# A program and its careful substitute in one block, with the flag's branch moved ahead of each engine's last work

## Chip, cores and metric

The kernel runs on the 8 cores of one Trainium2 chip, each with its own part of the target rows. The metric is the device time in microseconds of the slowest core.

## What is computed

One graph-attention layer over 4096 nodes of width 512, with a feed-forward part behind it and a last normalisation. Every core computes 512 of the 4096 target rows.

```python
hs, ht = layer_norm(x, ln1), layer_norm(h_target, ln1)      # then masked by nodemask
q, k, v = ht @ Wq + bq, hs @ Wk + bk, hs @ Wv + bv          # 8 heads of 64, q / sqrt(64)
logits  = where(adj != 0, q @ k.T, -1e30)
ht = ht + softmax(logits) @ v @ Wo + bo
ht = layer_norm(ht, ln2)
y  = ht + gelu(ht @ W1) @ W2                                # 512 -> 2048 -> 512
out = (x + y - mean) / sqrt(var + 1e-5)
```

## The kernel before

`program` writes two complete programs. The first, `fast`, computes everything under assumptions on the data's range (a shift of the exponentials that is taken from few scores, and a node mask that is one everywhere). Near its end the vector engine works out whether they held: `guard` looks at the denominators, `guard_over_partitions` writes 0 or 1 into the one-element tile `out_of_range`. The second, `attempt(..., careful=True)`, computes everything again in a safer way. It is written for all engines, but with the data of this case the flag is 0 and none of it is executed.

The two stand in two blocks. A block gives each of the five engines (SP, the DMA queue; POOL; ACT; DVE; PE, TensorE) an instruction stream of its own and closes with a barrier of all five: each engine drains and reports (`barrier_..._gather`), POOL collects the reports and releases them (`barrier_..._release`). The first block closes at the line that opens it, L2424, the second at L2447. At the start of the second block, `if_out_of_range` lets each engine load the flag from on-chip memory into a register (L2452) and jump over its careful program if it is 0 (L2453):

```python
def if_out_of_range(eng, work):
    flag = eng.value_load(scr["out_of_range"][0:1, 0:1], min_val=0, max_val=1)
    with eng.If(flag > 0):
        work(eng)
```

An engine's order of work is the order in which its function is written; only semaphores tie the engines together. In `fast`, the work goes by 8 chunks of 512 source nodes; for each, keys and values are projected, and 16 units (4 pairs of heads by 4 blocks of 128 sources) are scored, exponentiated, masked and multiplied by the values. Then come the output projection, a normalisation, and the feed-forward part over 16 blocks `f` of 128 hidden columns. There, for each f, ACT splits the weights into a high and POOL (L1602) into a low half, TensorE makes `up(f)` (L2384), ACT the activation (L1817) and its high half, DVE the low half of the activation (L2106), and TensorE `down(f, q)` (L2394) for four tiles of 128 rows, the last three f tile by tile. At f = 10 DVE writes the flag (L1999).

The end of each engine's stream, before the change:

- SP: `load_w12(2)`, `load_w12(3)`, then for each of four row tiles a wait for `out_ok` and the store (L1553), then a wait until all four have landed.
- POOL: the low halves of the weights for f = 0 to 15, then four inverse standard deviations (L1574), each when DVE has the variance.
- ACT: the activations of f = 15.
- DVE: the low halves for f = 0 to 15, then `total` and `result` for the four row tiles: residual, moments, normalisation.
- PE: `down` for the last three f.

Of the kernel before, what the change touches and what calls it, by code (L numbers as in the profile page):

```python
# [40 lines left out]
QT = CH // P  # L41
ST = N // P
PAIRS = H // 2
FT = F // P
# [1202 lines left out]
    return mem  # L1247


def fast(nc, io, scr, mem):  # L1250

    WEIGHTS = "QKV"
    W_HALF = (slice(0, KT // 2), slice(KT // 2, KT))
# [6 lines left out]
    def sem(name):  # L1260
        return nc.alloc_semaphore("f_" + name)
# [55 lines left out]
    def up_bank(f):  # L1317
# [1 line left out]

    mask_in, ln1_in, cols_in, late_in, adj_in, whole_x_in = (sem(n) for n in (  # L1320
        "mask_in", "ln1_in", "cols_in", "late_in", "adj_in", "whole_x_in"))
    ht_in, xt_in = ([sem(f"{n}{q}") for q in range(QT)] for n in ("ht_in", "xt_in"))
    z_in = [sem(f"z_in{i}") for i in range(HEAD_X)]
    w_in = [[sem(f"w{n}{half}_in") for half in range(2)] for n in WEIGHTS]
    raw_in = [sem(f"raw_in{i}") for i in range(4)]
    rank_dma = sem("rank_dma")

    ident_ok = sem("ident_ok")
# [29 lines left out]
    apart = [u for u in fill if u < UNITS and u % QT > 0]  # L1358
    first_both = place[fill[0][0][0]]
    together = {t: fill[u][0][-1] for u in fill for t in fill[u][0]}  # L1360

    add_at, adds = {}, 0
    for u, (p, m, j) in enumerate(units):
# [63 lines left out]
    def sync(sp):  # L1427
# [41 lines left out]
                sp.dma_start(rank_raw[at:at + 4], rank_raw[0:4]).then_inc(rank_dma, 16)  # L1469

        ht_rows = io["h_target"].rearrange("(q p) d -> q p d", p=P)
        sp.dma_start(ht[:, 0], ht_rows[0]).then_inc(ht_in[0], 16)
        for i, name in enumerate(("ln1_scale", "ln1_bias")):
            sp.dma_start(mem["rows"][0:1, i], io[name].unsqueeze(0)).then_inc(ln1_in, 16)
        for q in range(1, QT):
            sp.dma_start(ht[:, q], ht_rows[q]).then_inc(ht_in[q], 16)
        sp.dma_start(mem["cols"][:], io["cols"]).then_inc(cols_in, 16)
        load_w(0)
        sp.dma_start(x_first, io["x"][0:CH].rearrange("(q p) d -> p q d", p=P)).then_inc(whole_x_in, 16)
# [56 lines left out]
        w12_rows = io["w12"].rearrange("(g f p) n -> g p f n", p=P, g=4)  # L1536

        def load_w12(i):
            half = mem[f"w12_raw{i // 2}"]
            sp.dma_start(half[:, 4 * (i % 2):4 * (i % 2) + 4], w12_rows[i]).then_inc(raw_in[i], 16)  # L1540

        load_w12(0)
        load_w12(1)
# [4 lines left out]
        load_w12(2)  # L1548
        load_w12(3)
        out_rows = io["out"].rearrange("(q p) d -> q p d", p=P)  # L1550
        for q in range(QT):
            sp.wait_ge(out_ok, q + 1)
            sp.dma_start(out_rows[q], ht[:, q]).then_inc(out_done, 16)  # L1553
        sp.wait_ge(out_done, 16 * QT)

    def gpsimd(pool):
        pool.memset(ident[:], 0.0).then_inc(ident_ok, 1)
# [42 lines left out]
        for f in range(FT):  # L1600
            pool.wait_ge(f_hi_ok, f + 1)
            pool.tensor_tensor(w12[:, f % WR, 1], raw(f), w12[:, f % WR, 0].bitcast(F32), ALU.subtract).then_inc(f_lo_ok, 1)  # L1602
            if f == 1:
                for q in range(QT):
                    inverse_std(1, q)
        for q in range(QT):
            inverse_std(2, q)

    def weights_lo(eng, kind, half):

# [6 lines left out]
    def scalar(act):  # L1617
# [174 lines left out]

        act.activation(mem["warm"][:], nm[:, 0:1], ACT.Gelu_apprx_tanh)
        def split(f):
            act.wait_ge(raw_in[f // 4], 16)
            if f < WR:
                act.wait_ge(pv_ok, UNITS * NC)
            else:
                act.wait_ge(down_ok, down_count(f - WR))
            act.copy(w12[:, f % WR, 0], raw(f)).then_inc(f_hi_ok, 1)  # L1800
# [12 lines left out]
        for f in range(FT):  # L1813
            act.wait_ge(up_ok, f + 3)
            if f >= 2:
                act.wait_ge(g_lo_ok, f - 1)
            act.activation(g32[:, f % 2], up_bank(f), ACT.Gelu_apprx_tanh)  # L1817
            if f >= GR:
                act.wait_ge(down_ok, down_count(f - GR))
            act.activation(g_hi[:, f % GR], up_bank(f), ACT.Gelu_apprx_tanh).then_inc(gelu_ok, 1)  # L1820
            if f + 3 < FT:
                split(f + 3)

    def vector(dve):
        def moments(n, q):

            i = QT * n + q + 1
            dve.wait_ge(*(ht_in[q], 16) if n == 0 else (h1_ok if n == 1 else y_ok, q + 1))
            if n > 0:
                dve.wait_ge(mv_ok, i - QT)  # L1830
            dve.bn_stats(stats[:, q], ht[:, q]).then_inc(stats_ok, 1)  # L1831
            dve.wait_ge(stats_ok, i)
            dve.bn_aggr(mv[:, n % 2, q], stats[:, q]).then_inc(mv_ok, 1)
            dve.wait_ge(mv_ok, i)
            if n > 0:
                dve.wait_ge(rstd_ok, i - QT)
            dve.tensor_scalar(var_e[:, q:q + 1], mv[:, n % 2, q, 1:2], EPS, None, ALU.add).then_inc(var_ok, 1)
# [261 lines left out]
        take(("H", 2))  # L2099
        take(("H", 3))  # L2100

        for f in range(FT):
            dve.wait_ge(gelu_ok, f + 1)
            if f >= GR:
                dve.wait_ge(down_ok, down_count(f - GR))
            dve.tensor_tensor(g_lo[:, f % GR], g32[:, f % 2], g_hi[:, f % GR].bitcast(F32), ALU.subtract).then_inc(g_lo_ok, 1)  # L2106
            if f == 1:
                guard()
            if 5 <= f < 5 + QT:
                q = f - 5  # L2110
                if q == 0:
                    dve.wait_ge(whole_x_in, 32)
                dve.wait_ge(filled, place["H", q] + 1)
                dve.tensor_tensor(ht[:, q], ht[:, q], x_own[:, q], ALU.add).then_inc(hx_ok, 1)
            if f == 10:
                guard_over_partitions()
# [10 lines left out]
            dve.tensor_scalar(ht[:, q], ht[:, q], mv[:, 0, q, 0:1], rstd[:, q:q + 1],  # L2127
                              ALU.subtract, ALU.mult).then_inc(out_ok, 1)

        for q in range(QT):  # L2130
            total(q)
            if q > 0:
                result(q - 1)
        result(QT - 1)
        dve.wait_ge(guard_all, 3)

    def down_count(f, q=QT - 1):

# [4 lines left out]
    def tensor(pe):  # L2143
# [268 lines left out]
        for q in range(QT):  # L2412
            for f in range(FT - QMAJOR, FT):
                down(f, q)

    return {"sync": sync, "gpsimd": gpsimd, "scalar": scalar, "vector": vector, "tensor": tensor}


def program(nc, io):
    scr = {"top": nc.dram_tensor("scr_top", (PAIRS, 2 * T), F32, kind="Internal").ap(),  # L2420
           "cols": nc.dram_tensor("scr_cols", (2, P, 4 * QT), F32, kind="Internal").ap()}
    with ExitStack() as ctx:
        scr["out_of_range"] = ctx.enter_context(nc.sbuf_tensor("out_of_range", [1, 1], I32))
        with ExitStack() as first, nc.Block() as block:  # L2424
            engines = fast(nc, io, scr, fast_regions(first, nc))

            @block.sync
            def _(sp):
                engines["sync"](sp)

            @block.gpsimd
            def _(pool):
                engines["gpsimd"](pool)

            @block.scalar
            def _(act):
                engines["scalar"](act)

            @block.vector
            def _(dve):  # L2440
                engines["vector"](dve)

            @block.tensor
            def _(pe):
                engines["tensor"](pe)

        with ExitStack() as second, nc.Block() as block:  # L2447
            again = attempt(nc, io, scr, regions(second, nc), careful=True)

            def if_out_of_range(eng, work):  # L2450

                flag = eng.value_load(scr["out_of_range"][0:1, 0:1], min_val=0, max_val=1)  # L2452
                with eng.If(flag > 0):  # L2453
                    work(eng)

            @block.sync
            def _(sp):
                if_out_of_range(sp, again["sync"])

            @block.gpsimd  # L2460
            def _(pool):
                if_out_of_range(pool, again["gpsimd"])

            @block.scalar
            def _(act):
                if_out_of_range(act, again["scalar"])

            @block.vector
            def _(dve):
                if_out_of_range(dve, again["vector"])  # L2470

            @block.tensor
            def _(pe):
                if_out_of_range(pe, again["tensor"])


# [31 lines left out]
```

## Time and profile before

| what | value |
|---|---|
| median of three times | 607.79 us (606.96, 607.79, 609.17) |
| profiled execution: slowest core | core 7, 607.4 us |
| its span, first to last instruction | 607.4 us |
| spans of the 8 cores | 603.0 to 607.4 us |
| busy share of PE, DVE, ACT, POOL | 93%, 78%, 51%, 13% |
| chain that ended last | PE 84%, DVE 7%, ACT 4% |

An engine's span of work is not its sequencer's. The sequencer takes the instructions in order, waits for semaphores, branches, loads registers and issues DMAs; such instructions carry a q behind the engine's name (PE's sequencer stands as PEldq or PEq), and they do not count as busy. A DRAIN is the sequencer's wait until its engine has finished; COMPARE_BRANCH also is how a closing branch is recorded that first waits for a semaphore.

### The profile page before, as it was taken

To read this page: it belongs to the slowest core of one execution; us is meant where nothing else is said; L and a number is where in the kernel's file an instruction comes from. 1 tells how busy PE (TensorE), PEld (TensorE's weight loads), DVE (VectorE), ACT (ScalarE), POOL (GpSimd) and SP (SyncE) were. 2 spreads that over 40 slices of the span, in tenths; PEclk is the share of its full clock that TensorE was granted. 3 is DMA by queue.
4 is the path that set the end of the run, shared out by engine and by line. 5 is a ranking of instruction groups with operands and counts; after the bars stand their busy time and mean duration, and the time that the engine had idled before them with its cause. 6 is when DMAs were issued, how large, how long until landed. Compare 5 with 4: busy or idle time off the path is not lost.

```text
span 607.4 us, 9348 instructions; the slowest of 8 cores (603.0 to 607.4 us)
## 1 busy us (share of the span) xinstructions
PE 563.0 (93%) x3559; PEld 373.8 (62%) x3559; DVE 471.6 (78%) x560; ACT 307.9 (51%) x393; POOL 76.2 (13%) x60
## 2 busy tenths in 40 slices
PE   3898899999999999999999999999889978999992
PEld 1666457666656656666666566665344657888871
DVE  5867787699999989989999998887878686344434
ACT  2575445656565655656655665555456523333420
POOL 2320000000001001000100100000110124344411
PEclk9999999999999999999999999999878898999997
DMA  7852254323313313131331111210620136000002
GB/s 235 251 141 70 20 153 57 107 56 68 90 35 90 41 55 116 3 89 53 71 88 34 39 4 36 61 44 2 195 83 0 21 113 214 1 0 1 1 1 73
DMA packets 35789, 42.67 MB, mean 70 GB/s; under 512 B 17347, under 2 KB 17347, under 8 KB 35738
## 3 DMA queue, kind: packets, MB, share of 16 engines
q1 hardware_dynamic: 35738, 42.01, 25.8%
q8 instruction: 30, 0.49, 0.3%
q14 instruction: 21, 0.17, 0.1%
HBM read 40.72 MB, written 1.11 MB: 69 GB/s over the span
## 4 chain that ended last, share of the span: by engine, by line
PE 84%; DVE 7%; ACT 4%; issue 3%; DMA 0%; ACTq 0%; POOLq 0%; SPq 0%; POOL 0%; DVEq 0%
PE f_w_ps L2216 26%; PE f_acc_ps L2279 17%; PE f_s_ps L2268 16%; PE f_acc_ps L2384 8%; PE f_acc_ps L2394 3%; PE f_w_ps L2198 3%; PE f_s_ps L2394 3%; ACT f_prob L1772 2%; PE f_w_ps L2189 1%; DVE f_prob L1945 1%; PE f_w_ps L2293 1%; PE f_acc_ps L2321 1%; PE f_acc_ps L2237 1%; DVE f_stats L1831 1%; ACT f_prob L1776 1%
## 5 line engine op out<-in xcount | busy, mean ns | idle before, releaser
L1772 ACT ACTIVATE f_prob<-f_s_ps,f_top,f_x_scale 128x1024 f32<-128x1024 f32 x114 | 137.6, 1207 | 121.4 <-PE f_s_ps L2268 100.7
L1945 DVE TENSOR_TENSOR f_prob<-f_prob,f_edge 128x1024 f32<-128x1024 f32 x128 | 157.6, 1231 | 42.0 <-ACT f_prob L1772 34.7
L2216 PE MATMUL f_w_ps<-f_wkv,f_zt 64*128 64x512 f32 x768 | 180.6, 389 | 0.0
L2216 PE MATMUL f_w_ps<-f_zt,f_wkv 64*128 64x512 f32 x720 | 174.8, 389 | 0.0
L1964 DVE TENSOR_TENSOR f_sums<-f_sums,f_prob 128x1024 f32<-128x1024 f32 x120 | 149.0, 1242 | 4.2
L2216 PEld LDWEIGHTS f_w_ps<-f_zt,f_wkv 64*128 64x128 f32 x720 | 132.3, 184 | 16.9 <-DVE f_kst L1922 0.3
L2216 PEld LDWEIGHTS f_w_ps<-f_wkv,f_zt 64*128 64x128 f32 x768 | 136.7, 184 | 8.7
L2268 PE MATMUL f_s_ps<-f_q,f_kst 64*128 64x512 f32 x768 | 119.7, 413 | 11.5 <-ACT f_prob L1772 6.9
L2279 PE MATMUL f_acc_ps<-f_prob,f_v 128*64 128x512 f32 x512 | 130.1, 631 | 0.0
L2268 PEld LDWEIGHTS f_s_ps<-f_q,f_kst 64*128 64x128 f32 x768 | 69.6, 186 | 74.0 <-ACT f_prob L1772 27.6
L2279 PEld LDWEIGHTS f_acc_ps<-f_prob,f_v 128*64 128x64 f32 x512 | 32.3, 141 | 62.3 <-issue 56.4
L2106 DVE TENSOR_TENSOR f_hg<-f_prob,f_hg 128x512 fp32r<-128x512 f32 x16 | 28.1, 1759 | 47.0 <-ACT f_hg L1820 47.0
L2384 PE MATMUL f_acc_ps<-f_hg,f_w 128*128 128x512 f32 (+1 forms) x216 | 48.3, 378 | 3.6 <-DVE f_hg L1918 3.6
L1579 POOL TENSOR_TENSOR f_x_rstd<-f_x_var,f_minus_half 128x4 f32<-128x4 f32 x8 | 13.8, 1724 | 295.2 <-DVE f_x_var L1872 295.2
L1602 POOL TENSOR_TENSOR f_w<-f_w_raw,f_w 128x1024 fp32r<-128x1024 f32 x16 | 38.3, 2399 | 82.1 <-ACT f_w L1800 82.1
L2384 PEld LDWEIGHTS f_acc_ps<-f_hg,f_w 128*128 128x128 f32 x216 | 39.1, 201 | 10.7 <-DVE f_hg L1918 4.2
L1800 ACT CAST f_w<-f_w_raw 128x1024 fp32r<-128x1024 f32 x16 | 16.7, 1049 | 42.8 <-PE f_s_ps L2394 41.6
L1693 ACT CAST f_kst<-f_w_ps 128x512 fp32r<-128x512 f32 x32 | 18.7, 584 | 34.7 <-PE f_w_ps L2189 34.7
L1776 ACT ACTIVATE f_prob<-f_s_ps,f_top,f_x_scale 128x512 f32<-128x512 f32 x28 | 20.3, 774 | 19.9 <-PE f_s_ps L2268 19.8
L1633 ACT ACTIVATE f_zt<-f_xt,f_cols 128x512 fp32r<-128x512 f32 x32 | 22.3, 715 | 8.8 <-PE f_w_ps L2189 8.8
L2394 PE MATMUL f_acc_ps<-f_w,f_hg 128*128 128x512 f32 x96 | 24.4, 391 | 0.5 <-DVE f_hg L2106 0.5
L1922 DVE TENSOR_TENSOR f_kst<-f_w_ps,f_kst 128x512 fp32r<-128x512 f32 x32 | 22.0, 686 | 3.4 <-ACT f_kst L1693 3.2
(133 smaller groups left out, 476.5 us busy)
## 6 DMA issues: line engine op xcount, KB each, us to landing
f_xt<-in_xt SPq DMA_DIRECT2D x32, 256.0 KB, 4.4
f_adj<-in_adj_t SPq DMA_DIRECT2D x16, 512.0 KB, 4.4
f_w_raw<-in_w SPq DMA_DIRECT2D x4, 2048.0 KB, 13.5
f_z<-in_x SPq DMA_DIRECT2D x28, 256.0 KB, 2.7
f_ht<-in_h_target SPq DMA_DIRECT2D x4, 256.0 KB, 4.1
f_sums<-in_Wq SPq DMA_DIRECT2D x2, 512.0 KB, 6.8
f_v<-in_x SPq DMA_DIRECT2D x1, 1024.0 KB, 10.3
f_sums<-in_Wk SPq DMA_DIRECT2D x2, 512.0 KB, 13.9
```

The source lines that it names most:

```text
L1602: pool.tensor_tensor(w12[:, f % WR, 1], raw(f), w12[:, f % WR, 0].bitcast(F32), ALU.subtract).then_inc(f_lo_ok, 1)
L1633: act.activation(zt[c % 2][0][:, k], xt[:, k], ACT.Copy, scale=scale_col[:, k:k + 1]).then_inc(x_hi_ok, 1)
L1772: act.activation(prob[:, u % PR], s_ps[:], ACT.Exp, bias=top[:, 3, m:m + 1], scale=scale).then_inc(exp_ok, 2)
L1776: act.activation(prob[:, u % PR, h], s_ps[:, h], ACT.Exp, bias=top[:, 3, m:m + 1], scale=scale).then_inc(exp_ok, 1)
L1945: dve.tensor_tensor(prob[:, u % PR], prob[:, u % PR], edge[:, p % 2, j].unsqueeze(1).broadcast_to([P, 2, T]), ALU.mult).then_inc(prob_ok, 1)
L1964: dve.tensor_tensor(sums[:, m], first, prob[:, u % PR], ALU.add).then_inc(added, 1)
L2106: dve.tensor_tensor(g_lo[:, f % GR], g32[:, f % 2], g_hi[:, f % GR].bitcast(F32), ALU.subtract).then_inc(g_lo_ok, 1)
L2216: last = pe.matmul(task_bank(task), x, y, start=((part, k, i) == (0, 0, 0)), stop=False)
L2268: last = pe.matmul(s_ps[:, h], kst[rows, m, b, j * P:(j + 1) * P], q[rows, m], start=(i == 0), stop=(i == 2))
L2279: last = pe.matmul(acc_ps[rows, m], v_sb[:, p % 2, j, m * P + h * HD:m * P + (h + 1) * HD], prob[:, u % PR, h], start=((p, j) == (0, 0)), ...
L2384: last = pe.matmul(up_bank(f)[:, targets], w12[:, f % WR, b, cols], h2t[a][:, k, targets], start=(k == 0 and i == 0), stop=(k == KT - 1 an ...
L2394: last = pe.matmul(attn_bank(q), g[:, f % GR, cols], w12[:, f % WR, b, D:], start=(f == 0 and i == 0), stop=(f == FT - 1 and i == 2))
```

## The change

One block holds both programs. The regions of memory are laid out as before, one program's after the other's at the same places, and the careful program is written inside the fast one's streams. A new function `end_by_flag` stands at the end of every engine's stream: it waits until the flag is written, loads it, and branches. The engine's last work (`finish`) is written twice: once ahead of the careful program in the arm for flag 1, once in the `Else` arm for flag 0. The careful arm also meets the other engines at a semaphore, `fast_end`, before it begins. PE and ACT have no `finish`: they branch behind all of their work. SP's `finish` is the four stores and the wait for them, POOL's the last four inverse deviations, DVE's the low halves of f = 13 to 15 and all of `total` and `result`. The barrier at the end of the first block, and the wait of DVE for its own flag, go. The four of the target's rows and the four of the feed-forward weights become four in all, counted up to 32.

```diff
-def fast(nc, io, scr, mem):
+def fast(nc, io, scr, mem, again):
+    fast_end = nc.alloc_semaphore("f_fast_end")
...
-    ht_in, xt_in = ([sem(f"{n}{q}") for q in range(QT)] for n in ("ht_in", "xt_in"))
+    ht_w12_in, xt_in = ([sem(f"{n}{q}") for q in range(QT)] for n in ("ht_w12_in", "xt_in"))
...
+    def end_by_flag(eng, name, finish):
+        eng.wait_ge(guard_all, 3)
+        flag = eng.value_load(scr["out_of_range"][0:1, 0:1], min_val=0, max_val=1)
+        with eng.If(flag > 0):
+            if finish:
+                finish()
+            eng.drain().then_inc(fast_end, 1)
+            eng.wait_ge(fast_end, 5)
+            again[name](eng)
+        if finish:
+            with eng.Else():
+                finish()
...
-        for q in range(QT):
-            sp.wait_ge(out_ok, q + 1)
-            sp.dma_start(out_rows[q], ht[:, q]).then_inc(out_done, 16)
-        sp.wait_ge(out_done, 16 * QT)
+        def store():
+            for q in range(QT):
+                sp.wait_ge(out_ok, q + 1)
+                sp.dma_start(out_rows[q], ht[:, q]).then_inc(out_done, 16)
+            sp.wait_ge(out_done, 16 * QT)
+        end_by_flag(sp, "sync", store)
...
-        for q in range(QT):
-            inverse_std(2, q)
+        def last_scales():
+            for q in range(QT):
+                inverse_std(2, q)
+        end_by_flag(pool, "gpsimd", last_scales)
...
-            act.wait_ge(raw_in[f // 4], 16)
+            act.wait_ge(ht_w12_in[f // 4], 32)
...
+        end_by_flag(act, "scalar", None)
...
-        for q in range(QT):
-            total(q)
-            if q > 0:
-                result(q - 1)
-        result(QT - 1)
-        dve.wait_ge(guard_all, 3)
+        def last_rows():
+            for f in range(FT - 3, FT):
+                hidden(f)
+            for q in range(QT):
+                total(q)
+                if q > 0:
+                    result(q - 1)
+            result(QT - 1)
+
+        for f in range(FT - 3):
+            hidden(f)
+        end_by_flag(dve, "vector", last_rows)
...
+        end_by_flag(pe, "tensor", None)
...
-        with ExitStack() as first, nc.Block() as block:
-            engines = fast(nc, io, scr, fast_regions(first, nc))
+        with ExitStack() as first:
+            fast_mem = fast_regions(first, nc)
+        with ExitStack() as second:
+            again = attempt(nc, io, scr, regions(second, nc), careful=True)
+        engines = fast(nc, io, scr, fast_mem, again)
+        with nc.Block() as block:
...
-        with ExitStack() as second, nc.Block() as block:
-            again = attempt(nc, io, scr, regions(second, nc), careful=True)
-            def if_out_of_range(eng, work):
-                flag = eng.value_load(scr["out_of_range"][0:1, 0:1], min_val=0, max_val=1)
-                with eng.If(flag > 0):
-                    work(eng)
```

In the order of the instructions, SP at its end before the change (f_w_raw are the feed-forward weights; the rows behind the branch belong to the careful program):

```order
L1540 DMA f_w_raw<-in_w 128x4x1024
L1553 DMA out<-f_ht 128x512 [waits f_out_ok] x4
L2424 UNCONDITIONAL_BRANCH [waits f_out_done]
L2456 UNCONDITIONAL_BRANCH [waits barrier_Pool_Activation_PE_DVE_SP_release]
L2452 TENSOR_LOAD out_of_range
L2452 ISA x2
L2453 COMPARE_AND_BRANCH
L335 DMA z<-in_x 128x512 x2
```

and now, from the same weight load on, with the last rows of the stream (lines are those of the changed kernel):

```order
L1555 DMA f_w_raw<-in_w 128x4x1024
L1366 TENSOR_LOAD out_of_range [waits f_guard_all]
L1366 ISA x2
L1367 COMPARE_AND_BRANCH
L1570 DMA out<-f_ht 128x512 [waits f_out_ok] x4
L335 DMA z<-in_x 128x512 [waits f_out_done,f_fast_end]
...
L1367 UNCONDITIONAL_BRANCH [waits c_out_done]
L1570 DMA out<-f_ht 128x512 [waits f_out_ok] x4
L1374 UNCONDITIONAL_BRANCH [waits f_out_done]
```

The load and the branch moved from behind the stores and a barrier to ahead of the stores. The stores stand twice; the pair that flag 0 runs is the last of the stream.

DVE around the flag before the change (f_hg is the split activation):

```order
L1997 TENSOR_REDUCE f_out_of_range_f<-f_w_ps 1x1 [waits f_guard_all]
L1999 CAST out_of_range<-f_out_of_range_f 1x1 [waits f_guard_all]
L2106 TENSOR_TENSOR f_hg<-f_prob,f_hg 128x512 [waits f_down_ok,f_gelu_ok] x5
L2122 TENSOR_TENSOR f_ht<-f_acc_ps,f_ht 128x512 [waits f_hx_ok,f_down_ok]
L1831 BN_STATS f_stats<-f_ht 128x6 [waits f_mv_ok,f_y_ok]
```

and now, with the end of its stream:

```order
L2023 CAST out_of_range<-f_out_of_range_f 1x1 [waits f_guard_all]
L2130 TENSOR_TENSOR f_hg<-f_prob,f_hg 128x512 [waits f_down_ok,f_gelu_ok] x2
L1366 TENSOR_LOAD out_of_range [waits f_guard_all]
L1366 ISA x2
L1367 COMPARE_AND_BRANCH
...
L1367 UNCONDITIONAL_BRANCH [waits c_guard_all]
L2130 TENSOR_TENSOR f_hg<-f_prob,f_hg 128x512 [waits f_down_ok,f_gelu_ok] x3
L2146 TENSOR_TENSOR f_ht<-f_acc_ps,f_ht 128x512 [waits f_hx_ok,f_down_ok]
...
L1374 UNCONDITIONAL_BRANCH
```

The five low halves behind the flag are now two ahead of the branch and three behind it, at the far end of the stream.

PE at its end before the change:

```order
L2394 MATMUL f_s_ps<-f_w,f_hg 128x512 x2
L2424 UNCONDITIONAL_BRANCH
L2472 UNCONDITIONAL_BRANCH [waits barrier_Pool_Activation_PE_DVE_SP_release]
L2452 TENSOR_LOAD out_of_range
L2452 ISA x2
L2453 COMPARE_AND_BRANCH
```

and now:

```order
L2424 MATMUL f_s_ps<-f_w,f_hg 128x512 x2
L1366 TENSOR_LOAD out_of_range [waits f_guard_all]
L1366 ISA x2
L1367 COMPARE_AND_BRANCH
L966 MATMUL w_ps<-ident,z 128x128 [waits c_z_ok,c_ident_ok,f_fast_end]
```

No barrier stands any more between its last matmul and the load. The flag is waited for instead.

## Rows read from the trace of the kernel before

**Rows 1.** The head of the page: span of the slowest core and of all.

```profile
span 607.4 us, 9348 instructions; the slowest of 8 cores (603.0 to 607.4 us)
```

**Rows 2.** Windows view: stretch; busy us of PE, PEld, DVE, ACT, POOL; PEclk; DMA.

```profile
599.40:607.40 8.00, 0.00 (x0) 0.00 (x0) 0.00 (x0) 0.00 (x0) 0.00 (x0) 0.50 0.18 63
```

**Rows 3.** Waits of SP's queue: total us, times, longest us.

```profile
SPq L1553 <- DVE f_ht L2127: 101.9, 4, 97.6
...
SPq L2447 <- PEq L2447: 4.2, 1, 4.2
...
SPq L2424 <- DMA out<-f_ht: 1.7, 1, 1.7
```

**Rows 4.** Line view L2424 (first barrier): ns min/median/max, first and last start us.

```profile
L2424 ACTq DRAIN  x1: 1116/1116/1116, 586.8 to 586.8; - x1
L2424 PEldq DRAIN  x1: 4267/4267/4267, 591.5 to 591.5; - x1
...
L2424 SPq COMPARE_BRANCH  x1: 33/33/33, 601.4 to 601.4; - x1
L2424 SPq DRAIN  x1: 13/13/13, 601.6 to 601.6; - x1
...
L2424 PEldq EVENT_SEMAPHORE  x1: 51/51/51, 601.7 to 601.7; - x1
```

**Rows 5.** Line view L2452 (load of the flag), vector engine.

```profile
L2452 DVEq TENSOR_LOAD <-out_of_range x1: 548/548/548, 601.8 to 601.8; - x1
```

**Rows 6.** Line view L2453 (branch on the flag).

```profile
L2453 ACTq COMPARE_BRANCH  x1: 45/45/45, 602.6 to 602.6; - x1
...
L2453 SPq COMPARE_BRANCH  x1: 50/50/50, 602.7 to 602.7; - x1
L2453 DVEq COMPARE_BRANCH  x1: 67/67/67, 602.7 to 602.7; - x1
L2453 PEldq COMPARE_BRANCH  x1: 4362/4362/4362, 602.8 to 602.8; - x1
```

**Rows 7.** Line view L2447 (second barrier).

```profile
L2447 SPq DRAIN  x1: 18/18/18, 603.2 to 603.2; - x1
L2447 ACTq DRAIN  x1: 51/51/51, 606.3 to 606.3; - x1
L2447 DVEq DRAIN  x1: 19/19/19, 606.3 to 606.3; - x1
L2447 PEldq DRAIN  x1: 36/36/36, 607.2 to 607.2; - x1
...
L2447 PEldq EVENT_SEMAPHORE  x1: 51/51/51, 607.4 to 607.4; - x1
```

**Rows 8.** Timeline of DVE, 566 to 584 us: start us, us, instruction, idle before.

```profile
566.62 0.14 DVE L1999 CAST out_of_range<-f_out_of_range_f 1x1 int32<-1x1 f32 x1
...
575.27 2.01 DVE L2106 TENSOR_TENSOR f_hg<-f_prob,f_hg 128x512 fp32r<-128x512 f32 x1 [3.43 <-ACT f_hg L1820]
580.71 2.61 DVE L2106 TENSOR_TENSOR f_hg<-f_prob,f_hg 128x512 fp32r<-128x512 f32 x2 [3.43 <-ACT f_hg L1820]
```

**Rows 9.** Line view L1553: SP's stores of the output.

```profile
L1553 SPq DMA_DIRECT2D out<-f_ht x4: 332/345/357, 594.0 to 599.3; - x4
```

**Rows 10.** Timeline of POOL, 578 to 593 us.

```profile
579.77 2.40 POOL L1602 TENSOR_TENSOR f_w<-f_w_raw,f_w 128x1024 fp32r<-128x1024 f32 x1 [3.04 <-ACT f_w L1800]
591.52 0.55 POOL L1574 TENSOR_TENSOR f_rstd<-f_var_e,f_minus_half 128x1 f32<-128x1 f32 x1 [9.35 <-DVE f_var_e L1837]
```

**Rows 11.** Timeline of all engines, 586 to 596 us: PE and ACT.

```profile
586.55 1.52 PE L2394 MATMUL f_acc_ps<-f_w,f_hg 128*128 128x512 f32 x6
586.75 0.60 ACT L1817 ACTIVATE f_prob<-f_acc_ps 128x512 f32<-128x512 f32 x1 [4.35 <-PE f_acc_ps L2384]
...
588.61 3.02 PE L2394 MATMUL f_acc_ps<-f_w,f_hg 128*128 128x512 f32 x12 [0.55 <-DVE f_hg L2106]
```

**Rows 12.** Line view L2453 on core 2.

```profile
L2453 PEldq COMPARE_BRANCH  x1: 4498/4498/4498, 601.7 to 601.7; - x1
```

More of the change, by code:

```diff
@@ L1321, in fast @@
         "mask_in", "ln1_in", "cols_in", "late_in", "adj_in", "whole_x_in"))
-    ht_in, xt_in = ([sem(f"{n}{q}") for q in range(QT)] for n in ("ht_in", "xt_in"))
+    ht_w12_in, xt_in = ([sem(f"{n}{q}") for q in range(QT)] for n in ("ht_w12_in", "xt_in"))
     z_in = [sem(f"z_in{i}") for i in range(HEAD_X)]
     w_in = [[sem(f"w{n}{half}_in") for half in range(2)] for n in WEIGHTS]
-    raw_in = [sem(f"raw_in{i}") for i in range(4)]
     rank_dma = sem("rank_dma")
@@ L1471, in sync @@
         ht_rows = io["h_target"].rearrange("(q p) d -> q p d", p=P)
-        sp.dma_start(ht[:, 0], ht_rows[0]).then_inc(ht_in[0], 16)
+        sp.dma_start(ht[:, 0], ht_rows[0]).then_inc(ht_w12_in[0], 16)
         for i, name in enumerate(("ln1_scale", "ln1_bias")):
@@ L1475, in sync @@
         for q in range(1, QT):
-            sp.dma_start(ht[:, q], ht_rows[q]).then_inc(ht_in[q], 16)
+            sp.dma_start(ht[:, q], ht_rows[q]).then_inc(ht_w12_in[q], 16)
         sp.dma_start(mem["cols"][:], io["cols"]).then_inc(cols_in, 16)
@@ L1539, in load_w12 @@
             half = mem[f"w12_raw{i // 2}"]
-            sp.dma_start(half[:, 4 * (i % 2):4 * (i % 2) + 4], w12_rows[i]).then_inc(raw_in[i], 16)
+            sp.dma_start(half[:, 4 * (i % 2):4 * (i % 2) + 4], w12_rows[i]).then_inc(ht_w12_in[i], 16)
         load_w12(0)
@@ L1827, in moments @@
             i = QT * n + q + 1
-            dve.wait_ge(*(ht_in[q], 16) if n == 0 else (h1_ok if n == 1 else y_ok, q + 1))
+            dve.wait_ge(*(ht_w12_in[q], 16) if n == 0 else (h1_ok if n == 1 else y_ok, q + 1))
             if n > 0:
@@ L2100, in vector, with hidden @@
         take(("H", 3))
-        for f in range(FT):
+        def hidden(f):
             dve.wait_ge(gelu_ok, f + 1)
@@ L2445, in _ @@
                 engines["tensor"](pe)
-        with ExitStack() as second, nc.Block() as block:
-            again = attempt(nc, io, scr, regions(second, nc), careful=True)
-            def if_out_of_range(eng, work):
-                flag = eng.value_load(scr["out_of_range"][0:1, 0:1], min_val=0, max_val=1)
-                with eng.If(flag > 0):
-                    work(eng)
[L2456 to L2474, printed above, removed]
 def kernel(**inputs):
```

## Prediction

> **What bounds the kernel now.** I read the page's head first. The slowest core's span is 607.4 us and the other cores end from 603.0 us on, so I argue on that core [rows 1]. The median of the three times shown is 607.79 us, 0.4 us above the profiled execution; I work out differences on the profile and take them off the median.
>
> The page's chain of work that ended last stops with the last computing instruction and says nothing of what follows. The windows view shows that stretch: from 599.4 to 607.4 us no engine computes anything, and some DMA runs [rows 2]. The waits of SP name what it holds: 1.7 us for the last output store to land, and then 4.2 us at the second block's closing barrier, for TensorE's sequencer [rows 3]. The chain before it is not what the diff changes, so I leave it.
>
> The sequencers' own instructions tell how these 8 us pass. SP sees the last store landed at 601.4 us, joins the first barrier at 601.6, and the engines go through it at 601.7 [rows 4]. Then all five load the flag at the same time, DVE in 0.55 us [rows 5], and come to the branch between 602.6 and 602.8 us [rows 6]. The branch itself is where they differ. The flag is 0, so each one jumps over its careful program to the second block's end. SP is there 0.5 us after its branch began (602.7 to 603.2); ACT needs 3.7 us (602.6 to 606.3), DVE 3.6 (602.7 to 606.3), and TensorE's branch is recorded at 4.362 us and its next instruction starts at 607.2 [rows 6, 7]. The last semaphore wait starts at 607.4 [rows 7]. So what bounds the end is one far jump of TensorE's sequencer, begun only when the last store has landed, though the flag was written at 566.6 us [rows 8].
>
> **The change part by part.** Removed from the path: the second barrier, the load and the jump behind the landing. The same TensorE instruction passes the first barrier at 601.7 [rows 4] and the second at 607.4 [rows 7]: 5.7 us. In the changed kernel there is one closing barrier, and SP comes to it as it now comes to the first one.
>
> Added: each engine loads the flag and jumps by itself, before its last work or after it. None of this is cheaper than now; it must be covered. I charge 0.9 us from the start of the load to the branch (DVE: 601.8 to 602.7) [rows 5, 6], and the jumps of [rows 6, 7].
>
> SP: it is behind its last weight load, and would wait there up to 97.6 us for the first finished output tile [rows 3]. The flag stands at 566.8 us; 0.9 + 0.5 us later SP is in its arm, and its first store starts at 594.0 [rows 9]. Behind the waiting SP only those four stores are queued. Cost nothing, with 26 us to spare, also if its jump became a far one of 4.4.
>
> POOL: its last weight split ends at 579.77 + 2.40 = 582.2; its next work is released by DVE at 591.5 [rows 10]. Load and jump end at 583.6 with SP's 0.5 us for the jump, or at 587.5 with TensorE's 4.4. Nothing in both cases.
>
> ACT: its last work is done when its drain ends, 586.8 + 1.1 = 587.9 [rows 4]. Load and jump end at 587.9 + 0.9 + 3.7 = 592.5, with 9 us to the barrier. Nothing.
>
> DVE is the one that jumps in the middle of a chain. Its low half of f = 12 ends at 575.27 + 2.01 = 577.3 [rows 8]. If the load starts only then, DVE is back at 577.3 + 0.9 + 3.6 = 581.8, where it now starts f = 13 at 580.7: 1.1 us late. The low halves of f = 13 and 14 take 2.6 us together [rows 8], so they are ready by 584.4. TensorE first reads f = 13 in the group that starts at 586.55 [rows 11], and ACT's last activations start at 586.75 behind TensorE, not behind DVE [rows 11]. That leaves 2.1 us. If the sequencer runs the load while f = 12 is still computing, DVE is not late at all. Bounds: 0 to 1.1 us late on DVE, 0 on the path at both; I take 0.
>
> One rule speaks against putting the branch there. The Trainium skill (Runtime: NRT & Kernel Launch, Instruction fetch mechanics) says that a taken branch whose target lies outside the two instruction pages an engine holds must wait for a DMA to fetch that page. The trace agrees: the three engines with long careful programs need 3.6 to 4.4 us, SP with its short one 0.5. By that rule alone, without the slack, the sum would be -5.7 + 0.9 + 3.6 = -1.2 us and the time 606.6 us.
>
> TensorE: its sequencer is free at 591.5 and its matmuls drain by 591.5 + 4.3 = 595.8 [rows 4]. If it loads the flag at once, the jump ends at 591.5 + 0.9 + 4.4 = 596.8; if only after the drain, at 595.8 + 0.9 + 4.4 = 601.1, or 601.2 with the longest such branch seen on another core, 4.498 us [rows 12]. SP joins the barrier at 601.6 in either case. I take nothing, with 0.4 us to spare at the worse end. This is the thinnest cover of all, and a jump that takes longer than 4.9 us there is paid in full.
>
> The exits: SP, POOL and DVE leave their arm by another branch. The order shows that it is the last row of each, with nothing but the block's end behind it; the branch of this kind that SP takes now begins at 601.4 and its drain starts at 601.6 [rows 4], the same 0.2 us. The merged semaphores change a count (32 for 16) on waits whose first 16 arrived at the start; no instruction is added. The copies of the last work in the careful arms are not executed. Nothing.
>
> Sum: -5.7 us, so 601.7 us on the profile's basis and 607.79 - 5.7 = 602.1 us on that of the median.
>
> **The rivals.** *TensorE is late.* If the load waits for the drain and the fetch shares the DMA engines with the last stores, the jump grows. A jump of 6.5 us, half as long again, would end at 603.2, 1.6 us behind SP: 603.7 us. For it: the stores are issued from 594.0 to 599.3 us [rows 9], where the jump would lie. Against it: the three far jumps that are now taken together show no more than 4.5 us. *The exit is a far jump.* If SP's branch out of its arm were one like DVE's, 3.6 us instead of 0.2 would lie behind the landing: 602.1 + 3.4 = 605.5 us, still 0.4% faster. Against it stands what the order shows. *Nothing moves.* If the engines still met after the landing ahead of their jumps, the 5.7 us would stay: 607.8 us. The order speaks against it: no barrier stands before the loads. *Slower: DVE's jump is not covered.* DVE takes it between f = 12 and f = 13, and every microsecond over 3.6 + 2.1 = 5.7 us delays TensorE's last matmuls and with them the end. The gain is used up at 5.7 + 5.7 = 11.4 us; at 14 us the time would be 602.1 + 14 - 5.7 = 610.4 us. It needs a jump three times the longest seen. For it: the profile shows no branch in the middle of a program. Against it: the rows of DVE's own jump [rows 6, 7].
>
> **How the numbers follow.** Chances: forecast 0.86, TensorE late 0.06, far exit 0.04, nothing moves 0.02, slower 0.02. The time predicted is that of the forecast, 602.1 us. The three times shown, each less 5.7, lie from 601.3 to 603.5; I widen this to 601.0 below, for another core may then be the slowest, and to 603.8 above, which takes in TensorE's late jump. A measurement of this kernel tells about 0.3% (1.8 us) from no change. Faster by more than that: forecast, TensorE late and most of far exit, 0.95; within it 0.03; slower 0.02.
>
> **What would show it right or wrong.** Right: one closing barrier; SP's wait for the stores followed by its drain within 0.2 us and the end 0.4 us after the landing; flag loads of SP near 567 us, DVE near 576 or 577, POOL near 580 to 582, ACT near 588, TensorE between 591.5 and 596; the gap of TensorE before its last groups still 0.55 us, released by f = 15 [rows 11]. Wrong: a wait of SP for TensorE at the barrier of over 0.3 us; TensorE waiting for the low half of f = 13 or 14; a gap between SP's last branch and its drain; a stretch before 566 us that became longer or shorter, as none of its instructions is moved.

## The result, and the profile after

| | before | changed |
|---|---|---|
| times | 606.96 to 609.42 us, median 608.72 of six | 603.64 to 604.04 us in five runs, 638.44 us in the sixth; median of all six 603.82 us, of the five 603.66 us |
| changed / before | | 0.9914, interval 0.9897 to 0.9932 |
| span of the profiled execution's slowest core | 607.4 us | 601.9 us (its time: 603.66 us) |

The changed kernel takes 0.9% less: 5.2 us by the ratio, with an interval of 4.1 to 6.3 us. In one of its six runs, and in many runs of the experiments below, some cores had a lower granted clock; the times of such runs are left out of the comparisons, and the profiles of e0_after, e8 and e9_after are read only in the last stretch, where TensorE has no work, or on their other cores.

The page's head gives the span, and the windows view the stretch behind DVE's last instruction (columns as in [rows 2]):

```profile
span 601.9 us, 9336 instructions; the slowest of 8 cores (596.8 to 601.9 us)
```

```profile
599.27:601.86 2.59, 0.00 (x0) 0.00 (x0) 0.00 (x0) 0.00 (x0) 0.00 (x0) 0.50 0.50 187
```

The idle end is 2.59 us long, where it was 8.00 us [rows 2]. The waits of SP's queue (total us, times, longest us) say what is left in it:

```profile
SPq L1570 <- DVE f_ht L2151: 30.6, 4, 26.3
...
SPq L1374 <- DMA out<-f_ht: 1.8, 1, 1.8
...
SPq L2460 <- PEq L2460: 0.2, 1, 0.2
```

The landing of the last store is still there, 1.8 us for 1.7 us [rows 3]. The 4.2 us for TensorE's sequencer have become 0.2 us. The line views of the flag's load (L1366) and of the branch on it (L1367; ns min/median/max, first and last start in us) show where the work went that used to follow the landing:

```profile
L1366 SPq TENSOR_LOAD <-out_of_range x1: 480/480/480, 566.7 to 566.7; - x1
...
L1366 DVEq TENSOR_LOAD <-out_of_range x1: 543/543/543, 575.2 to 575.2; - x1
...
L1366 POOLq TENSOR_LOAD <-out_of_range x1: 496/496/496, 579.7 to 579.7; - x1
...
L1366 ACTq TENSOR_LOAD <-out_of_range x1: 470/470/470, 586.7 to 586.7; - x1
...
L1366 PEldq TENSOR_LOAD <-out_of_range x1: 492/492/492, 591.4 to 591.4; - x1
```

```profile
L1367 SPq COMPARE_BRANCH  x1: 50/50/50, 567.6 to 567.6; - x1
L1367 DVEq COMPARE_BRANCH  x1: 72/72/72, 576.1 to 576.1; - x1
L1367 POOLq COMPARE_BRANCH  x1: 45/45/45, 580.8 to 580.8; - x1
L1367 ACTq COMPARE_BRANCH  x1: 45/45/45, 587.4 to 587.4; - x1
L1367 PEldq COMPARE_BRANCH  x1: 3530/3530/3530, 592.3 to 592.3; - x1
```

Before, all five loads began at about 601.8 and all five branches between 602.6 and 602.8 us [rows 5, 6]. Now they lie apart, from 566.7 to 592.3 us. The last branch, TensorE's, takes 3.5 us where it took 4.4. The line views of SP's way out of its arm (L1374) and of the block's one closing barrier (L2460):

```profile
L1374 SPq COMPARE_BRANCH  x1: 38/38/38, 601.5 to 601.5; - x1
```

```profile
L2460 ACTq DRAIN  x1: 46/46/46, 590.0 to 590.0; - x1
L2460 PEldq DRAIN  x1: 38/38/38, 595.9 to 595.9; - x1
...
L2460 SPq DRAIN  x1: 13/13/13, 601.6 to 601.6; - x1
...
L2460 PEldq EVENT_SEMAPHORE  x1: 51/51/51, 601.8 to 601.8; - x1
```

SP sees the landing at 601.45, drains at 601.62, and TensorE's last semaphore wait starts at 601.80. On each of the 8 cores the end comes 0.40 us after the landing; before it was 5.90 to 6.23 us.

To judge whether the moved branches delay anything, the timeline of DVE around its jump (columns as in [rows 8]):

```profile
566.56 0.14 DVE L2023 CAST out_of_range<-f_out_of_range_f 1x1 int32<-1x1 f32 x1
...
575.21 2.00 DVE L2130 TENSOR_TENSOR f_hg<-f_prob,f_hg 128x512 fp32r<-128x512 f32 x1 [3.44 <-ACT f_hg L1843]
580.65 2.61 DVE L2130 TENSOR_TENSOR f_hg<-f_prob,f_hg 128x512 fp32r<-128x512 f32 x2 [3.43 <-ACT f_hg L1843]
```

At the flag and at f = 12 DVE is 0.06 us ahead of [rows 8]. Its load starts, to the hundredth, at 575.22, while the f = 12 instruction that began at 575.21 is still running. Its branch is at 576.11, its jump is over at 578.95, and f = 13 starts at 580.65, released by ACT after the same 3.43 us of waiting as in [rows 8]. TensorE's timeline has the same gap before its last groups, 0.54 us for 0.55, and the same releaser [rows 11]:

```profile
588.55 3.04 PE L2424 MATMUL f_acc_ps<-f_w,f_hg 128*128 128x512 f32 x12 [0.54 <-DVE f_hg L2130]
```

The one stretch that is not the same is the last store's way to memory. The line view of SP's stores, and the DMA view from the end of DVE's work to the landing (queue: packets, MB, share):

```profile
L1570 SPq DMA_DIRECT2D out<-f_ht x4: 332/338/359, 593.9 to 599.3; - x4
```

```profile
q1 hardware_dynamic: 265, 0.48, 58.2%
q14 instruction: 1, 0.01, 1.2%
```

From the last issue to the landing the 8 cores took 2.10 to 2.30 us, median 2.25; before 2.02 to 2.17, median 2.08. Beside the store's packets there is an instruction packet, which the kernel before does not have there.

**The sum over the three pieces of the end**, medians of the 8 cores: from TensorE's last matmul to the last store's issue 3.63 us before and 3.63 after; from the issue to the landing 2.08 and 2.25; from the landing to the end 6.07 and 0.40. The whole, from TensorE's last matmul to the end, has a median of 11.74 us before and 6.28 us after, a gain of 5.46 us. Below it is called "the tail". Its range over 8 cores is so narrow (11.60 to 11.97 before, 6.13 to 6.33 after) that one profiled execution settles tenths of a microsecond that the times can't. Outside the span the changed kernel has a little less as well: time less the slowest core's span was 2.05 to 2.21 us in the runs of the kernel before and 1.75 to 1.94 in its own.

### The profile page after: what moved, and what is told of

It is laid out like the page before. It is cut to its first block, busy times and chain, and to the rows that moved or that the text cites. A ratio compares the mean times of both kernels' runs of the same rounds, so it can differ in the third digit from the quotient of the medians.

```text
span 601.9 us, 9336 instructions; the slowest of 8 cores (596.8 to 601.9 us)
## 1 busy us (share of the span) xinstructions
PE 562.7 (93%) x3559; PEld 373.3 (62%) x3559; DVE 471.4 (78%) x560; ACT 307.9 (51%) x393; POOL 76.2 (13%) x60
## 3 DMA queue, kind: packets, MB, share of 16 engines
HBM read 40.72 MB, written 1.11 MB: 70 GB/s over the span
## 4 chain that ended last, share of the span: by engine, by line
PE 84%; DVE 7%; ACT 5%; issue 3%; DMA 0%; POOLq 0%; SPq 0%; POOL 0%; ACTq 0%; DVEq 0%
PE f_w_ps L2246 27%; PE f_acc_ps L2309 17%; PE f_s_ps L2298 16%; PE f_acc_ps L2414 8%; PE f_acc_ps L2424 3%; PE f_w_ps L2228 3%; PE f_s_ps L2424 3%; ACT f_prob L1795 2%; PE f_w_ps L2219 1%; DVE f_prob L1969 1%; PE f_w_ps L2323 1%; PE f_acc_ps L2351 1%; PE f_acc_ps L2267 1%; DVE f_stats L1855 1%; ACT f_prob L1799 1%
## 5 line engine op out<-in xcount | busy, mean ns | idle before, releaser
L2414 PEld LDWEIGHTS f_acc_ps<-f_hg,f_w 128*128 128x128 f32 x216 | 39.0, 200 | 10.6 <-DVE f_hg L1942 4.1
L2424 PE MATMUL f_acc_ps<-f_w,f_hg 128*128 128x512 f32 x96 | 24.5, 392 | 0.5 <-DVE f_hg L2130 0.5
```

Of the source, the lines that this page charges most:

```text
L2414: last = pe.matmul(up_bank(f)[:, targets], w12[:, f % WR, b, cols], h2t[a][:, k, targets], start=(k == 0 and i == 0), stop=(k == KT - 1 an ...
L2424: last = pe.matmul(attn_bank(q), g[:, f % GR, cols], w12[:, f % WR, b, D:], start=(f == 0 and i == 0), stop=(f == FT - 1 and i == 2))
```

## Experiments

In what follows a far jump is the one of ACT, DVE or TensorE over its careful program, which takes 2.4 us and more; SP's and POOL's takes about 0.5 us and is called near. The theory: the gain is the load and the far jumps that no longer begin behind the landing; the barrier that goes is worth a few tenths. Rivals: the barrier and the merged blocks themselves give much of it; the far jump is dear only because three engines take it at once, so that spreading them is the gain; one engine's move, TensorE's, gives all of it.

**e0_before, e0_after, e9_after: the two kernels again.** No edit.

> The kernel before once more, timed in five rounds beside the changed one, to have the spans of all cores in every run. Theory (the far jump, the load and the second barrier are hidden, nothing else changes): from the landing of the last store to the last instruction 5.9 to 6.1 us on each core, as in its first profile (601.4 to 607.4); the time 1.8 us above the slowest core's span in every run. Rival (the change also lengthens the work by 0.7 us, for the median of the times fell by 4.9 us, not 5.7): the landing of the last store comes 0.7 us earlier here than in the changed kernel on cores of the same granted clock.

> The changed kernel once more. Theory: 0.3 to 0.4 us from the landing to the last instruction on every core, slowest spans 5.3 to 5.9 us below those of the kernel before, ratio 0.9903 to 0.9913; the gap between median times that differs from it comes from which core was slowest. Rival: ratio 0.992 or above in this run too, and a landing 0.7 us later.

> The changed kernel, timed once more in five rounds. Theory: ratio 0.9895 to 0.9925 to the kernel before, the time 1.75 to 1.95 us above the slowest core's span. Rival (the work ahead of the end became longer): a ratio above 0.993.

The kernel before came out at 0.9996 of itself (0.9983 to 1.0009), 609.47 us against a median of 609.18 of 17 runs, with a tail of 11.64 to 11.90 us. From the landing to the end it takes 5.96 to 6.19 us, the changed kernel 0.40 us on every core. The time outside the span of the kernel before, expected at 1.8 us, was 2.05 to 2.21 us. The changed kernel's two series left one time, 603.13 us, and so no ratio. Their tails are 6.14 to 6.63 and 6.13 to 6.61 us: the tail repeats, with a few longer ends on single cores (below, on the landing). The rival, 0.7 us more work ahead of the landing, falls: among the cores that were granted a clock of 0.980 up to their last matmul, this matmul ends at 594.15 to 595.71 us in the kernel before (8 cores of two profiles) and at 593.01 to 595.92 us in the changed one (10 cores of three), and the way of the last store is 0.17 us longer.

**e1_no_arms: the branch behind the last work on every engine.** The one block and the early branches of ACT and TensorE stay; the arms of SP, POOL and DVE go.

```diff
-        end_by_flag(sp, "sync", store)
+        store()
+        end_by_flag(sp, "sync", None)
...
-        end_by_flag(pool, "gpsimd", last_scales)
+        last_scales()
+        end_by_flag(pool, "gpsimd", None)
...
-        end_by_flag(dve, "vector", last_rows)
+        last_rows()
+        end_by_flag(dve, "vector", None)
```

> One block, but no last work in the arms: SP, POOL and DVE load the flag and branch behind all of their work, as PE and ACT do. Theory: DVE, whose jump is a far one, loads at 599.3 us, branches at 600.2 and is back after 2.8 to 3.6 us, at 603.0 to 603.8; SP is at the barrier at 601.5 + 0.2 + 0.9 + 0.5 = 603.0. The end comes 0.4 us behind the later one: 1.4 to 2.2 us after that of the changed kernel, and 3.5 to 4.3 us before that of the kernel before. Rival (the second barrier is what cost, the jumps cost nothing): the same as the changed kernel within 0.3 us.

Times of 604.00 and 605.24 us; tail 7.40 to 7.97 us, median 7.64. The line view of the closing barrier on its slowest core:

```profile
L2463 ACTq DRAIN  x1: 44/44/44, 588.6 to 588.6; - x1
L2463 PEldq DRAIN  x1: 38/38/38, 594.5 to 594.5; - x1
...
L2463 DVEq DRAIN  x1: 17/17/17, 601.4 to 601.4; - x1
L2463 SPq DRAIN  x1: 18/18/18, 601.7 to 601.7; - x1
```

ACT and TensorE are long there. DVE's far jump, begun behind its last row, and SP's load and near jump, begun behind the landing, end within 0.5 us of each other on each core, and on most of them SP is the last. So the arms, the larger part of the change's text, are worth 1.4 us of the 5.5. The medians' 1.36 us lies just under the expected 1.4 to 2.2 us.

**e2_pe_late: TensorE waits for the last output tile before its load.**

```diff
+        pe.wait_ge(out_ok, QT)
         end_by_flag(pe, "tensor", None)
```

> The changed kernel, but TensorE loads the flag only when DVE has finished the last output tile. Theory: load at 599.3, branch at 600.2, back after 3.5 to 4.4 us, at 603.7 to 604.6, where SP has been since 601.6; end 2.1 to 2.9 us after that of the changed kernel. Rival (the barrier cost, not the jump): no difference. Rival (jumps are longer when three are taken at once): the branch here, which is taken alone, shows 3.5 us as in the changed kernel and not 4.4 as before.

Times of 603.75 and 604.98 us; tail 8.50 to 8.96 us, median 8.66, so 2.4 us more than the changed kernel's. The load, the branch and the closing barrier (line views, columns as above):

```profile
L1366 PEldq TENSOR_LOAD <-out_of_range x1: 598/598/598, 596.9 to 596.9; - x1
```

```profile
L1367 PEldq COMPARE_BRANCH  x1: 3687/3687/3687, 597.9 to 597.9; - x1
```

```profile
L2461 SPq DRAIN  x1: 13/13/13, 599.4 to 599.4; - x1
L2461 PEldq DRAIN  x1: 37/37/37, 601.7 to 601.7; - x1
```

SP drains at 599.4 and TensorE at 601.7: a wait of 2.3 us for TensorE stands at the barrier, the same sort as the 4.2 us of [rows 3]. TensorE's jump is the only one in the air, and still takes 3.69 us; on the other cores 3.56 to 4.03. A far jump is dear by itself. It is also shorter than the 4.20 to 4.50 us of the kernel before, so company may add to it; e3, e6 and e7 ask that.

**e3_pe_act_late and e6_three_late: two and three far jumps at the same place.** e3 gives ACT the same wait. e6 also lets DVE load behind its last work. These two, e4 and e5 have one time each (607.67, 608.52, 609.63 and 608.73 us, beside 614.12 us of the kernel before in that series); one time gives no ratio, so they are read by their tails.

```diff
 e3
+        act.wait_ge(out_ok, QT)
         end_by_flag(act, "scalar", None)
...
+        pe.wait_ge(out_ok, QT)
         end_by_flag(pe, "tensor", None)
 e6, besides
-        end_by_flag(dve, "vector", last_rows)
+        last_rows()
+        end_by_flag(dve, "vector", None)
```

> The changed kernel, but TensorE and ACT both load the flag only when DVE has finished the last output tile. Theory (far jumps taken at once lengthen each other: three at once 4.20 to 4.50 us for TensorE in the kernel before, alone 3.39 to 4.03 so far): with two at once TensorE's branch takes 3.8 to 4.3 us and ACT's 2.7 to 3.4 instead of 2.5 to 2.75; end 8.7 to 9.3 us behind TensorE's last matmul, where it is 6.2 to 6.3 in the changed kernel and 8.4 to 8.9 with TensorE alone late. Rival (the length depends on the engine and the place in the program alone): TensorE's and ACT's branches as long as when taken alone, 3.4 to 4.0 and 2.5 to 2.75 us.

> One block; DVE branches behind all of its work, TensorE and ACT load the flag when DVE has finished the last output tile, SP and POOL as in the changed kernel. So the three far jumps are again taken at once, as in the kernel before, but 2 us sooner and without a barrier ahead of them. Theory: TensorE's branch 4.2 to 4.5 us, DVE's jump 3.35 to 3.75, ACT's 2.6 to 3.9; TensorE back at 599.3 + 0.9 + 4.4 = 604.6 for a core whose last matmul ends at 595.7, end 9.1 to 9.5 us behind that matmul, which is 2.4 to 2.6 us sooner than in the kernel before (the wait for the landing, 2.1, and one barrier, 0.3 to 0.4). Rival (the block and its barrier cost, not the jumps): 6.2 to 6.5 us behind the last matmul.

Tails of 8.34 to 8.98 us (median 8.72) and 8.59 to 9.12 (8.86). Both expectations counted on a longer jump of TensorE when several are taken together, and this did not come. With ACT's jump beside it TensorE's is as long as alone (3.41 to 4.01 us), so the rival of e3 holds, though the median of its tails lies at the edge of the expected 8.7 to 9.3 us. With DVE's and ACT's it takes 3.61 to 4.18 us, and e6 came out below the expected 9.1 to 9.5 us. The branches of e6:

```profile
L1367 DVEq COMPARE_BRANCH  x1: 72/72/72, 602.0 to 602.0; - x1
L1367 ACTq COMPARE_BRANCH  x1: 45/45/45, 602.3 to 602.3; - x1
L1367 PEldq COMPARE_BRANCH  x1: 3907/3907/3907, 602.4 to 602.4; - x1
```

DVE starts 0.3 us ahead of ACT and 0.4 ahead of TensorE here, on other cores up to 0.6 ahead. DVE's own jump does grow with the company: 3.11 to 3.94 us to its next instruction, where it takes 2.91 to 3.50 in e1. TensorE's grows little (medians 3.71 us in e2, 3.79 in e3, 3.92 in e6), so the rival that it is dear only in a crowd falls; e7 takes the crowd up with all engines at one instant.

**e4_dve_f15: DVE's branch moved behind f = 15,** where nothing covers it.

```diff
-            for f in range(FT - 3, FT):
-                hidden(f)
             for q in range(QT):
                 total(q)
...
-        for f in range(FT - 3):
+        for f in range(FT):
             hidden(f)
         end_by_flag(dve, "vector", last_rows)
```

> The changed kernel with DVE's branch moved from behind the low half of f = 12 to behind that of f = 15, where only 1.06 us of idle time follow and not 3.4. Theory: load at 587.8 while f = 15 is computed, branch at 588.7, back at 591.5 to 591.8; the first residual starts there instead of 589.56, 2.0 to 2.2 us late, and as DVE has only 0.25 us of idle time in the chain behind it the end comes 1.7 to 2.0 us later: 7.9 to 8.3 us behind TensorE's last matmul instead of 6.2 to 6.3. Rival (a branch inside the stream costs DVE nothing, because it works on): no difference.

Tail 7.91 to 8.45 us, median 8.02: 1.7 us more. The branch, and the timeline of DVE in this kernel and in the changed one:

```profile
L1367 DVEq COMPARE_BRANCH  x1: 72/72/72, 592.8 to 592.8; - x1
```

```profile
591.92 0.69 DVE L2130 TENSOR_TENSOR f_hg<-f_prob,f_hg 128x512 fp32r<-128x512 f32 x1 [4.55 <-ACT f_hg L1843]
595.88 0.69 DVE L2146 TENSOR_TENSOR f_ht<-f_acc_ps,f_ht 128x512 f32<-128x512 f32 x1 [3.27 <-PE f_acc_ps L2422]
```

```profile
587.81 0.69 DVE L2130 TENSOR_TENSOR f_hg<-f_prob,f_hg 128x512 fp32r<-128x512 f32 x1 [4.55 <-ACT f_hg L1843]
589.56 0.69 DVE L2146 TENSOR_TENSOR f_ht<-f_acc_ps,f_ht 128x512 f32<-128x512 f32 x1 [1.06 <-PE f_acc_ps L2424]
```

In the changed kernel the first row tile's residual starts 1.06 us after f = 15's half, when TensorE has it. Here it starts 3.27 us after. The view puts this wait down to TensorE, but DVE's branch began at 592.82, and DVE's next instruction of any kind came 3.00 us later, at 595.82: its sequencer was in the jump. All of what follows on DVE, POOL and SP is late by it. So the choice of place, between f = 12 and f = 13, is worth 1.7 us, and an uncovered jump there is paid.

**e5_barriers: four empty blocks behind the one,** each with a closing barrier of five engines.

```diff
+        for _ in range(4):
+            with nc.Block() as block:
+                for on, eng in ((block.sync, nc.sync), (block.gpsimd, nc.gpsimd), (block.scalar, nc.scalar),
+                                (block.vector, nc.vector), (block.tensor, nc.tensor)):
+                    on(lambda e: None)
```

> The changed kernel with four more blocks behind it that hold nothing, so four more closing barriers of all engines. Theory: a barrier costs 0.3 to 0.45 us (0.40 from the landing to the last instruction in the changed kernel), so the end comes 1.0 to 1.8 us later. Rival (the second barrier itself was a large part of the 5.7 us): over 1 us for each, 4 us or more.

Tail 7.48 to 7.69 us. From the landing to the end it takes 1.71 us where the changed kernel takes 0.40: 1.31 us for four, 0.33 us a barrier. SP's waits there, 1.0 us in four:

```profile
SPq L1374 <- DMA out<-f_ht: 1.9, 1, 1.9
...
SPq L2483 <- PEq L2483: 1.0, 4, 0.3
```

**e7_all_at_landing and e8_pe_early: one block, but every load behind the landing; in e8 all but TensorE's.** e7 is e1 with a wait for the four stores ahead of each load on POOL, ACT, DVE and TensorE; e8 leaves out TensorE's wait.

```diff
+        pool.wait_ge(out_done, 16 * QT)
         end_by_flag(pool, "gpsimd", None)
...
+        act.wait_ge(out_done, 16 * QT)
         end_by_flag(act, "scalar", None)
...
+        dve.wait_ge(out_done, 16 * QT)
         end_by_flag(dve, "vector", None)
...
+        pe.wait_ge(out_done, 16 * QT)
         end_by_flag(pe, "tensor", None)
```

> One block, but all five engines wait until the last store has landed, and then load the flag and branch: the kernel before without its second barrier. Theory: the jump is nearly all of the cost, the barrier 0.35 to 0.4 us. The end comes 11.3 to 11.6 us behind TensorE's last matmul (11.6 to 12.0 in the kernel before, 6.1 to 6.4 in the changed one), if three far jumps begun within 0.2 us of each other lengthen each other as in the kernel before (TensorE 4.2 to 4.5 us, DVE 3.4 to 3.7). If TensorE's jump is only 3.4 to 4.0 us here, as when it was taken 0.4 us behind DVE's, the end is at 10.4 to 11.0 and the 4.2 to 4.5 belong to the place in the program, not to the crowd. Rival (the barrier and the second block cost): 6.5 to 7.5 us.

> As the run before it, but TensorE loads the flag and jumps behind its last matmul, as in the changed kernel. Theory: TensorE's jump is hidden, and what is late next is DVE's or ACT's: load 0.9 us, jump 2.6 to 3.6, barrier 0.3, so the end comes 9.6 to 10.6 us behind TensorE's last matmul; hiding TensorE's jump alone gives about 1 us of the 5.6, and the rest needs the others' moved too. Rival (TensorE's jump alone was the cost): 6.5 to 7.3 us, only SP's load and near jump left.

e7: one time, 608.66 us, about that of the kernel before; tail 11.16 to 11.54 us, median 11.40, against its 11.74. That is a kernel with the diff's one block and none of its order in time (the arms for the last work are not in it either), and it keeps 0.34 us of the 5.46, the size of one barrier in e5. Its branches and its barrier:

```profile
L1367 ACTq COMPARE_BRANCH  x1: 45/45/45, 601.8 to 601.8; - x1
...
L1367 DVEq COMPARE_BRANCH  x1: 72/72/72, 601.9 to 601.9; - x1
L1367 PEldq COMPARE_BRANCH  x1: 4387/4387/4387, 601.9 to 601.9; - x1
```

```profile
L2467 SPq DRAIN  x1: 57/57/57, 602.3 to 602.3; - x1
L2467 DVEq DRAIN  x1: 41/41/41, 605.3 to 605.3; - x1
L2467 ACTq DRAIN  x1: 80/80/80, 605.3 to 605.3; - x1
L2467 PEldq DRAIN  x1: 73/73/73, 606.4 to 606.4; - x1
```

The five branches begin within 0.16 us, and now TensorE's takes 4.27 to 4.57 us on the 8 cores, as before the change (4.20 to 4.50), where it takes 3.39 to 3.83 in the changed kernel. So a crowd that starts at one instant costs TensorE 0.5 to 0.8 us (medians 4.39 us here, 3.92 in e6, 3.55 in the changed kernel). That much of the 4.2 to 4.5 us belongs to the crowd and not to the place in the program; the larger part of the jump is there without it.

e8: tail 9.86 to 10.30 us, median 10.16. The barrier on its core 4:

```profile
L2466 PEldq DRAIN  x1: 73/73/73, 595.6 to 595.6; - x1
...
L2466 SPq DRAIN  x1: 58/58/58, 602.6 to 602.6; - x1
L2466 ACTq DRAIN  x1: 80/80/80, 605.0 to 605.0; - x1
L2466 DVEq DRAIN  x1: 41/41/41, 605.4 to 605.4; - x1
```

TensorE is there at 595.6, and the end still waits for DVE's 605.4 and ACT's 605.0. Moving TensorE's jump alone, the one that bounded the kernel, gives 1.2 us (11.40 to 10.16), then the next jump bounds it. The rival of the single engine falls.

## Why the prediction was right

The forecast was that one mechanism acts and all its moved costs are covered, -5.7 us. The time fell, and by the mechanism named. Its size was a little less than forecast, and the time lies at the upper edge of the range: 603.66 us inside it, 603.82 just outside 603.8, and 1.6 to 1.7 us above the 602.1 forecast. Point by point:

- **The removed stretch.** 5.7 us predicted between the two passes of the barrier; 5.67 us measured from the landing to the end (6.07 to 0.40). e7 and e5 split it: a barrier is 0.33 us, the rest is load and jumps. e1 shows that SP's, POOL's and DVE's together had to be moved, e2 that TensorE's had to be, and e8 that TensorE's alone is not enough; ACT's alone was not tried.
- **DVE, 0 to 1.1 us late, taken as 0.** It was 0 at its own next instruction, not only on the path: the load did not wait for the running f = 12 (575.22 against 575.21), and the back of the jump lay in DVE's wait for ACT. e4 shows that the same jump in another place is paid.
- **TensorE, the thinnest cover.** The load starts at 591.45, in the early of the two cases, and the drain at 595.93. SP drains at 601.62: 5.7 us to spare, not 0.4. The rival "TensorE is late" did not come about, though the stores were under way: the jump took 3.53 us, less than the 4.36 before, and it was taken alone.
- **ACT, POOL, SP.** ACT is through at 590.0 (at most 592.5 predicted), POOL's branch at 580.8 is followed by 10.6 us before its next work (591.46), SP's first store leaves at 593.9 as before (594.0). The loads of ACT, POOL and DVE came earlier than the signs named, at 586.7, 579.7 and 575.2 us for 588, 580 to 582 and 576 or 577: each began before its engine had done its last work ahead of it, which the prediction had weighed for DVE and TensorE alone. It changed nothing in the time.
- **The exits, 0.2 us.** 601.45 to 601.62. "The exit is a far jump" falls.
- **"Nothing moves" and "slower".** The first would have shown five loads behind the landing; e7 makes it happen, at 608.66 us. The second needed a DVE jump of over 11.4 us; the 8 cores show 2.81 to 3.11.
- **The rule on branches.** The Trainium skill (Runtime: NRT & Kernel Launch, Instruction fetch mechanics) says that a taken branch out of the two held pages waits for a DMA to fetch the target. The trace agrees: the DMA view of TensorE's jump, 592.35 to 595.93 us, has one packet on an instruction queue (queue: packets, MB, share). The result that the rule alone would give, 606.6 us, did not come, because DVE had nothing to do in that time; e4, where it had, ends 1.7 us later.

```profile
q8 instruction: 1, 0.02, 1.9%
```

Two terms missed by a little. **The base:** the prediction put the profiled execution 0.4 us below the median and took the 5.7 us from 607.79. The median of three was low: six runs give 608.72 and, in another series, 17 runs 609.18, and with about 2.1 us around the span a span of 607.4 belongs to some 609.5 us. That is 0.9 us of the miss. **The landing:** the prediction left the store's way to memory as it was; it takes 0.17 us longer, of which the last section tells. The time outside the span, which the prediction left as it was, fell by some 0.3 us and works the other way. What is left, a gain of 5.2 us by the ratio for the 5.7 forecast, lies inside the ratio's interval.

## What to carry to other kernels

When several engines wait at the end for the same late event and then do work that does not depend on it, move that work on every engine at once: moving the one that ends last gives only its distance to the next (here 1.2 of 5.5 us). A branch in the middle of an engine's program is free where its sequencer would wait anyway, and is paid where the engine is next on the path, as far as idle time does not cover it (1.7 us in e4), so choose the place by the idle time in the timeline. And compare a small change by a short stretch of all cores' traces, from a last matmul to the end, since its spread is 0.2 to 0.5 us where the times of the kernel before spread by 2.5.

## What the runs showed of the hardware

- **A sequencer loads a register while its engine computes.** DVE's load of the flag began 0.01 us after the instruction ahead of it, which ran 2.00 us; TensorE's began at 591.45, 4.2 us ahead of the end of its matmuls.
- **The price of a far jump depends on the engine and on company.** ACT's takes 2.46 to 2.69 us and DVE's 2.81 to 3.11 to the next instruction, TensorE's 3.39 to 3.83 by its own record, in the changed kernel; 2.77 to 3.70, 3.35 to 3.74 and 4.20 to 4.50 us with all at once before. With two, it is little: TensorE's beside ACT's (e3) has a median of 3.79 us for 3.71 alone (e2), ACT's and DVE's at one instant (e8) 2.84 and 3.27 us for 2.65 and 3.06 apart (e1).
- **Where a fetch of instructions lies beside the last store, the landing is later.** In the changed kernel an 8 KB packet of an instruction queue starts 0.55 to 0.60 us after the last store's issue and takes 0.41 to 0.78 us. Where it ends by 1.03 us (three cores), the landing comes 2.10 to 2.16 us after the issue; where it ends later (1.11 to 1.33, five cores), 2.24 to 2.30 us; the longest in the repeated runs ended at 1.45 and landed at 2.60. e7 and e8 have no such packet, as the DMA view of e7's last store shows, and land at 2.03 to 2.20 us:

```profile
q1 hardware_dynamic: 262, 0.47, 61.5%
```

  Which engine fetches there was not settled, and a run that moves that fetch alone was not tried; that the fetch is the cause of the 0.17 us is therefore likely, not shown.
- **A barrier of five engines that are all there** costs 0.33 us.
